# The last inverse transform of a spectral layer, summed partly inside the loop that mixes the modes

**Profiler page.** The page is one execution under the profiler, slowest core; times in us unless marked ns, Lnnn a source line. Parts: engine busy times, 40 slices in busy tenths (PEclk is TensorE's granted clock), DMA queues, the critical chain, the costliest instruction groups (busy, mean ns, idle before and its releaser), DMA issues.

```text
span 777.4 us, 16682 instructions; the slowest of 8 cores (764.9 to 777.4 us)
## 1 busy us (share of the span) xinstructions
PE 631.4 (81%) x7057; PEld 396.5 (51%) x7057; DVE 331.4 (43%) x524; ACT 278.6 (36%) x746; POOL 41.0 (5%) x31
## 2 busy tenths in 40 slices
PE   2898999999999999996999766756676665766668
PEld 1354778777477877774955332323233222322326
DVE  5589988777468887531722111111111111111113
ACT  0236745554165554531544322222222222122213
POOL 6232011000000000000000000000000000000000
PEclk9699999999999999998999977798889789698979
DMA  8863333453218224233999999999999999999952
GB/s 223 233 194 97 83 83 83 97 119 99 56 47 278 59 69 90 62 110 124 294 341 338 339 340 325 336 342 339 338 330 337 338 339 335 330 334 337 333 196 109
DMA packets 36545, 172.09 MB, mean 221 GB/s; under 512 B 4272, under 2 KB 13744, under 8 KB 17584
## 3 DMA queue, kind: packets, MB, share of 16 engines
q1 hardware_dynamic: 34880, 169.10, 68.6%
q10 hardware_dynamic: 1584, 1.83, 0.8%
HBM read 163.31 MB, written 6.55 MB: 218 GB/s over the span
## 4 chain that ended last, share of the span: by engine, by line
DMA 43%; PE 9%; ACT 0%; issue 0%; DVE 0%; SPq 0%; ACTq 0%; DVEq 0%
DMA weights<-wspec 22%; DMA pixels<-wspec 4%; DMA outer<-wspec 4%; DMA hat<-wspec 4%; DMA x<-wspec 4%; DMA xpad<-wspec 4%; PE l_ps L1452 3%; PE l_ps L1506 2%; PE l_ps L1426 1%; PE l_ps L1556 1%; PE l_ps L1464 1%; PE l_ps L1496 0%; PE l_ps L1491 0%; PE l_ps L1439 0%; PE l_ps L1433 0%
## 5 line engine op out<-in xcount | busy, mean ns | idle before, releaser
L1411 DVE COPY ys<-l_ps 128x256 f32<-128x256 f32 x128 | 54.4, 425 | 308.8 <-PE l_ps L1452 308.8
L1315 ACT ACTIVATE yt<-l_ps 64x32 f32<-64x32 f32 x256 | 49.3, 193 | 251.5 <-PE l_ps L1464 248.3
L371 ACT ACTIVATE samp<-turn_ps 128x512 f32<-128x512 f32 x156 | 86.5, 598 | 59.3 <-PE turn_ps L740 59.3
L569 DVE TENSOR_TENSOR outer<-rowh,hat 128x768 f32<-128x768 f32 (+1 forms) x116 | 92.8, 863 | 29.3 <-PE turn_ps L740 29.3
L1452 PE MATMUL l_ps<-weights,xs 128*16 128x256 f32 x800 | 63.4, 443 | 43.0 <-DMA weights<-wspec 42.9
L740 PEld LDWEIGHTS turn_ps<-table_ident,outer 128*128 128x128 f32 x624 | 71.4, 141 | 34.8 <-issue 21.2
L740 PE MATMUL turn_ps<-table_ident,outer 128*128 128x128 f32 x624 | 84.5, 275 | 2.1 <-ACT samp L371 2.1
L343 ACT ACTIVATE val<-v_ps 128x432 f32<-128x432 f32 (+1 forms) x86 | 43.0, 500 | 79.6 <-PE v_ps L694 77.5
L694 PE MATMUL v_ps<-samp,patch 64*64 64x144 f32 (+2 forms) x1928 | 66.9, 278 | 4.3 <-DVE val L524 2.6
L758 PE MATMUL conv_ps<-val,wcs 128*128 128x384 f32 (+1 forms) x192 | 67.9, 435 | 0.0
L694 PEld LDWEIGHTS v_ps<-samp,patch 64*64 64x64 f32 x1928 | 56.6, 133 | 15.9 <-ACT val L343 8.0
(11 more groups left out here) (129 smaller groups left out, 658.7 us busy)
## 6 DMA issues: line engine op xcount, KB each, us to landing
weights<-wspec SPq DMA_DIRECT2D x50, 1024.0 KB, 33.8
patch<-xn_scratch SPq DMA_DIRECT2D x72, 256.0 KB, 5.0
xpad<-wspec SPq DMA_DIRECT2D x16, 1024.0 KB, 33.7
pixels<-wspec SPq DMA_DIRECT2D x16, 1024.0 KB, 34.1
hat<-wspec SPq DMA_DIRECT2D x16, 1024.0 KB, 34.0
outer<-wspec SPq DMA_DIRECT2D x16, 1024.0 KB, 34.5
x<-wspec SPq DMA_DIRECT2D x14, 1024.0 KB, 34.6
pixels<-xq SPq DMA_DIRECT2D x16, 256.0 KB, 5.5
```

The lines of the kernel that those rows point to most:

```text
L371: act.activation(samp[:, :, 4 * k:4 * k + 4, 2 * (k % 3):2 * (k % 3) + W], turn_ps[bank(i, k)][:].rearrange("p (g r c) -> p g r c", g=DG, ...
L569: return dve.tensor_tensor(dst, rows[:, :, :, None].to_broadcast([128, n, WIN, WIN]), cols[:, :, None, :].to_broadcast([128, n, WIN, WIN]) ...
L1315: act.activation(dst, src, ACT.Identity).then_inc(s_ce, 1)
L1411: dve.tensor_copy(ys[n % 3][:].rearrange("p q o -> p (q o)"), m_ps[n % 3][:, 0:256]).then_inc(s_y, 1)
```

**Old kernel.**

| what | before |
|---|---|
| median of 3 runs | 774.24 us (772.27 to 774.87) |
| profiled execution | 779.22 us, span 777.4 us on the slowest core (core 6) |
| spans of the eight cores | 764.9 to 777.4 us |
| mean granted TensorE clock of the cores | 0.91 to 0.92 |
| busy over the span: PE, DVE, ACT | 81%, 43%, 36% |
| DMA, 700 to 720 us | 99% busy, 338 GB/s |
| DMA, 745 to 755 us | 44% busy, 181 GB/s |
| TensorE busy, 735 to 745 us | 4.52 of 10 us, clock 0.66 |
| last rows of the spectrum copied, first transposes of the inverse over ky | 762.65, 762.70 us |
| last addition | 774.31 to 775.00 us |

**Reference program.**

```python
# x: (8, 128, 64, 64); _gn is a group norm with 32 groups
x = x + deformable_conv(_gn(x), ...)          # layer 0: before the change, untouched by it
x = x + spectral_conv(_gn(x), w1, w2)         # layer 1: what the change is about

def spectral_conv(x):                         # x: (B, 128, 64, 64)
    xf = rfft2(x, norm='forward')
    top = einsum('bixy,ioxy->boxy', xf[:, :, :32, :32], w1)    # w: (128, 128, 32, 32) complex
    bot = einsum('bixy,ioxy->boxy', xf[:, :, -32:, :32], w2)
    out_fft = zeros((B, 128, 64, 33)); out_fft[:, :, :32, :32] = top; out_fft[:, :, -32:, :32] = bot
    return irfft2(out_fft, s=(64, 64), norm='forward')
```

**Patch.** The inverse over `ky` is split. The columns 0 to 27 (`KM`) are turned and summed inside the last twelve units of the mixing loop, one round of 512 pixels per unit (`FIRST` = 116), and added into the residual `xr`; their rows in `iw` for columns 28 to 31 are zero. Work for the last pair (turning and transforming its columns) moves to earlier units. The last 4 columns (`KL`) are gathered in `last`: four transposes, two copies of 256 columns, and then 16 matmuls of 32 partitions each (one for each quarter of partitions and each half of the columns) with a new table `iv`, loaded at the end of the loads. Their sums lie in eight PSUM banks. In four of them TensorE has first placed the sum so far by a matmul with the identity (`place_sum`), so that ScalarE can copy them out; to the other four VectorE adds the sum so far. The stores are eight of 256 KB as before, but each has two pieces of 256 numbers in each partition. The matmuls that only keep the clock up are narrower.

```diff
--- before.py
+++ after.py
@@ -1150,6 +1150,8 @@
 KX, KY = H, W // 2
+KL = 4
+KM = KY - KL
 MODES = 16
 RING = 17
@@ -1172,17 +1174,23 @@
     ih = np.zeros((KX, 2, H, 2))
     ih[:, 0, :, 0], ih[:, 1, :, 0], ih[:, 0, :, 1], ih[:, 1, :, 1] = np.cos(c), -np.sin(c), np.sin(c), np.cos(c)
-    iw = np.zeros((2, 2, KY, 2, W))
+    iw, iv = np.zeros((2, 2, KY, 2, W)), np.zeros((4, 4, 2, KL, 4, W))
     for n in range(KY):
         d = 2 * np.pi * n * w / W
         for i in range(2):
-            iw[i, 0, n, i] = np.cos(d) * (1 if n == 0 else 2)
-            iw[i, 1, n, i] = -np.sin(d) * (0 if n == 0 else 2)
-    f = lambda m: np.ascontiguousarray(m.reshape(128, 128).astype(np.float32))
-    return {"c_fw": f(fw), "c_fh": f(fh), "c_ih": f(ih), "c_iw": f(iw)}
-
-
-def build_l1(nc, x1, wspec, early, spare, s_w, tables, out):
+            if n < KM:
+                iw[i, 0, n, i] = np.cos(d) * (1 if n == 0 else 2)
+                iw[i, 1, n, i] = -np.sin(d) * (0 if n == 0 else 2)
+        for i in range(4):
+            if n >= KM:
+                iv[:, i, 0, n - KM, i], iv[:, i, 1, n - KM, i] = 2 * np.cos(d), -2 * np.sin(d)
+    f = lambda m: np.ascontiguousarray(m.reshape(128, -1).astype(np.float32))
+    return {"c_fw": f(fw), "c_fh": f(fh), "c_ih": f(ih), "c_iw": f(iw), "c_iv": f(iv)}
+def build_l1(nc, x1, wspec, c_iv, early, spare, s_w, tables, out):
@@ -1204,6 +1212,11 @@
         inverse = columns[:, 0]
+        rest = columns[:, 1].rearrange("p a k -> p (a k)")
+        last, iv = rest[:, 0:KL * HRI].rearrange("p (a k) -> p a k", k=KL), rest[:, KL * HRI:KL * HRI + 256]
+        turned = rest[:, KL * HRI + 256:KL * HRI + 768]
         xr = x1[0]
         xt, ct = spare[0:2], spare[2]
         yt, yk = [sb(f"yt{i}", [128, KX, 2, B]) for i in range(2)], sb("yk", [128, B, 128])
@@ -1217,7 +1230,12 @@
         banks = [ps(f"l1_ps{i}") for i in range(8)]
         xt_ps, w_ps, g_ps = banks[0:3], banks[3:7], banks[7]
         f_ps, k_ps, m_ps, y_ps, r_ps, z_ps, idle_ps = banks[0], banks[0], banks[2:5], (banks[1], banks[5]), banks[6][:, 0:128 * B], banks[6][:, 256:256 + 2 * HRI], banks[7]
-        t_ps, o_ps = banks[0:3], banks[3:7]
+        t_ps, o_ps, l_ps = banks[7], banks[0], (banks[1], banks[5])
+        q_ps = (banks[0], banks[7], banks[3], banks[6]), (banks[4], banks[2], banks[1], banks[5])
+        FIRST = NU * (PAIRS - 2) + 4
         s_xp, s_xt, s_w1, s_wc = sem("fw_image_turned"), sem("fw_image_copied"), sem("fw_columns"), [sem(f"fw_columns_copied{i}") for i in range(2)]
         s_bn, s_ag, s_mv, s_pg, s_fin, s_rt, s_root = sem("fw_measured"), sem("fw_aggregated"), sem("fw_statistics"), sem("fw_group"), sem("fw_final_step"), sem("fw_root"), sem("fw_exponent_set")
@@ -1225,8 +1243,15 @@
         s_ft, s_fe, s_fh, s_he = sem("mm_columns_turned"), sem("mm_columns_copied"), sem("mm_spectra"), sem("mm_spectra_scaled")
         s_c, s_ce, s_k, s_ke = sem("mm_channels_turned"), sem("mm_channels_copied"), sem("mm_modes_turned"), sem("mm_modes_copied")
         s_z, s_ze = sem("mm_rows"), sem("mm_rows_copied")
-        s_xr, s_tp, s_tc, s_o, s_oc, s_st = sem("in_residual_loaded"), sem("in_turned"), sem("in_turned_copied"), sem("in_columns"), sem("in_added"), sem("in_stored")
+        s_xr, s_tp, s_tc, s_o, s_oc = sem("in_residual_loaded"), sem("in_turned"), sem("in_turned_copied"), sem("in_columns"), sem("in_added")
+        s_iv, s_lt, s_lc, s_ld, s_lo = sem("last_table_loaded"), sem("last_turned"), sem("last_turned_copied"), sem("last_turned_copied_by_vector"), sem("last_columns")
+        s_la, s_lb, s_st = sem("last_added"), sem("last_copied"), sem("in_stored")
         block = ctx.enter_context(nc.Block())
+        def quarter(of, n):
+            half, r = divmod(n, 4)
+            return of[:, 2048 * half:2048 * (half + 1)].rearrange("p (i r f) -> p i r f", i=2, r=4)[:, :, r]
         def columns_of(b, q):
             return columns[:, b, 16 * q:16 * q + 16, :].rearrange("p a k -> p (a k)")
@@ -1254,10 +1279,11 @@
                 sp.wait_ge(s_mm, n - RING + 1)
                 sp.dma_start(ring[n % RING], wspec[n]).then_inc(s_w[n % RING], 16)
-            for q in range(NCH):
-                sp.wait_ge(s_oc, q + 1)
-                part = slice(512 * q, 512 * (q + 1))
-                sp.dma_start(out[:, part], xr[:, part]).then_inc(s_st, 16)
+            sp.wait_ge(s_ft, PAIRS)
+            sp.dma_start(iv, c_iv).then_inc(s_iv, 16)
+            for n in (0, 2, 1, 3, 4, 6, 5, 7):
+                sp.wait_ge(s_lb if n % 4 < 2 else s_la, n // 4 * 2 + n % 2 + 1)
+                sp.dma_start(quarter(out, n), quarter(xr, n)).then_inc(s_st, 16)
             sp.wait_ge(s_st, 16 * NCH)
         @block.gpsimd
@@ -1322,8 +1348,15 @@
             def rows_copied(y):
                 act.wait_ge(s_z, y + 1)
-                act.activation(inverse[:, :, 2 * y:2 * y + 2].rearrange("p a y -> p y a"),
+                dst = inverse[:, :, 2 * y:2 * y + 2] if 2 * y < KM else last[:, :, 2 * y - KM:2 * y - KM + 2]
+                act.activation(dst.rearrange("p a y -> p y a"),
                                z_ps.rearrange("p (y a) -> p y a", y=2), ACT.Identity).then_inc(s_ze, 1)
+            def rows_turned(n):
+                act.wait_ge(s_tp, n + 1)
+                if n >= 2:
+                    act.wait_ge(s_o, n - 1)
+                act.activation(xt[n % 2], t_ps[:], ACT.Identity).then_inc(s_tc, 1)
             columns_copied(0)
             act.wait_ge(s_rt, 1)
@@ -1337,20 +1370,22 @@
                         channels_copied(y - 1, NU - 1)
                     if u == 1 and y > 0:
                         modes_copied(y - 1)
-                    if u == 2 and y + 1 < PAIRS:
+                    if u == (2 if y + 2 < PAIRS else 1) and y + 1 < PAIRS:
                         columns_copied(y + 1)
                     if u == 3 and y > 0:
                         rows_copied(y - 1)
-                    if u == 5 and y + 1 < PAIRS:
+                    if u == (5 if y + 2 < PAIRS else 3) and y + 1 < PAIRS:
                         spectra_scaled(y + 1)
+                    if FIRST <= NU * y + u < FIRST + NCH:
+                        rows_turned(NU * y + u - FIRST)
             channels_copied(PAIRS - 1, NU - 1)
             modes_copied(PAIRS - 1)
             rows_copied(PAIRS - 1)
-            for n in range(NCH):
-                act.wait_ge(s_tp, n + 1)
-                if n >= 2:
-                    act.wait_ge(s_o, n - 1)
-                act.activation(xt[n % 2], t_ps[n % 3][:], ACT.Identity).then_inc(s_tc, 1)
+            act.wait_ge(s_lt, 1)
+            act.activation(turned[:, 0:256], l_ps[0][:, 0:256], ACT.Identity).then_inc(s_lc, 1)
+            for n in (0, 1, 4, 5):
+                act.wait_ge(s_lo, n + 1)
+                act.activation(quarter(xr, n), q_ps[n // 4][n % 4][:].rearrange("p (i f) -> p i f", i=2), ACT.Identity).then_inc(s_lb, 1)
         @block.vector
         def _(dve):
@@ -1405,16 +1440,24 @@
             dve.wait_ge(s_he, 3 * B)
             dve.tensor_tensor(xs[0][:, 0, 1, :, 0, 0], xs[0][:, 0, 1, :, 0, 0], shift[:], ALU.subtract).then_inc(s_dc, 1)
             for n in range(NU * PAIRS):
+                q = n - FIRST - 2
+                if 0 <= q < NCH:
+                    if q == 0:
+                        dve.wait_ge(s_xr, 16)
+                    dve.wait_ge(s_o, q + 1)
+                    part = xr[:, 512 * q:512 * (q + 1)]
+                    dve.tensor_tensor(part, o_ps[:], part, ALU.add).then_inc(s_oc, 1)
                 dve.wait_ge(s_mm, n + 1)
                 if n >= 3:
                     dve.wait_ge(s_c, n - 2)
                 dve.tensor_copy(ys[n % 3][:].rearrange("p q o -> p (q o)"), m_ps[n % 3][:, 0:256]).then_inc(s_y, 1)
-            for q in range(NCH):
-                if q == 0:
-                    dve.wait_ge(s_xr, 16)
-                dve.wait_ge(s_o, q + 1)
-                part = xr[:, 512 * q:512 * (q + 1)]
-                dve.tensor_tensor(part, o_ps[q % 4][:], part, ALU.add).then_inc(s_oc, 1)
+            dve.wait_ge(s_lt, 2)
+            dve.tensor_copy(turned[:, 256:512], l_ps[1][:, 0:256]).then_inc(s_ld, 1)
+            dve.wait_ge(s_oc, NCH)
+            for n in (2, 3, 6, 7):
+                dve.wait_ge(s_lo, n + 1)
+                part = quarter(xr, n)
+                dve.tensor_tensor(part, q_ps[n // 4][n % 4][:].rearrange("p (i f) -> p i f", i=2), part, ALU.add).then_inc(s_la, 1)
         @block.tensor
         def _(pe):
@@ -1484,16 +1527,49 @@
                 ins.then_inc(s_z, 1)
             def turn_rows(n):
-                if n >= 3:
-                    pe.wait_ge(s_tc, n - 2)
+                if n > 0:
+                    pe.wait_ge(s_tc, n)
+                else:
+                    pe.wait_ge(s_ze, KM // 2)
                 for m in range(4):
                     at = 4 * (4 * n + m)
-                    ins = pe.transpose(t_ps[n % 3][:, 128 * m:128 * m + 128], inverse[:, at:at + 4, :].rearrange("p a k -> p (a k)"), ident[:])
```

(76 more changed lines are left out.)

**After the run.** The kernel needs nearly the same time, 0.45% less.

| | before | after |
|---|---|---|
| median | 774.39 us | 769.81 us |
| profiled execution | 779.22 us | 770.51 us |
| spans of the eight cores | 764.9 to 777.4 us | 757.1 to 768.7 us |
| mean granted TensorE clock of the cores | 0.91 to 0.92 | 0.92 to 0.93 |
| TensorE, busy share of the span | 81% | 83% |

The ratio of after to before is 0.9955, with a 95% interval of 0.9938 to 0.9972: 2.2 to 4.8 us faster. The predicted time was 770.7 us.

The account below looks back on a forecast made before the run. DMA bounds the slowest core until its last weights arrive, then a TensorE, ScalarE and VectorE chain and the stores. About 4.5 us gained at the end, 1 us off for a late last mix: 774.2 - 3.5 = 770.7 us, range 767.2 to 774.2.

Parts of the forecast that it names:

- The inverse over ky goes; four turns, a copy, narrow matmuls and copies stay.: After the last mix: eight rounds leave the 15 us of inverse and stores; first quarter ready near 765, last near 767.5.
- the strongest way to a slower kernel: Narrow matmuls one after another, 5 us more than priced, and last mix delayed 2 us: end near 776; slower 0.08.
- Then the stores bind: 2.1 MB at 340 to 350 GB/s is 6 us.: At the end: stores take 6 us, last piece lands in up to 2 us more; end near 772.5 to 773.
- The last mix starts 1 us late.: In the loop's last slots: added work makes the last mix start late, 1 us taken off the gain.
- the turns and sums: In the loop: a turn (0.44) and sum (0.89) join a mix and channel turn, 2.8 us in 2.48 us slots.
- Stores in pieces of 1 KB cost some tenths.: At the end: stores in pieces of 1 KB instead of 2 KB may cost some tenths of a us more.
- the rounding: In the forecast's sum: said to hold the some tenths of a us that 1 KB store pieces may cost.

**Why the prediction was right.**

The prediction was 770.7 us and the kernel takes 769.81, against 774.39 before; the ratio is 0.9955 (0.9938 to 0.9972), so 2.2 to 4.8 us are gained, where 3.5 were forecast. The sum came out; two of its terms did so for another reason than the one given, the late last mix and the rate of the stores.

**The main cause** is that the sum over 28 of the 32 columns ky left the stretch behind the last weights. From the start of the last mix to the end of the span the eight cores took 20.0 to 21.4 us before and 15.6 to 15.8 after. With the same eight rounds put behind the loop this stretch was 31.3 to 32.7 us and the kernel took 788.62 us; with the rounds left out altogether it was 15.6 to 15.9, as with them inside the loop. So it is their place that pays. Where they now stand they do not hold back the last mix: with the rounds in the loop and without the placing matmuls it began 0.04 us after its last weights had landed, on all eight cores, as in the kernel before. Nor can they delay the weights, whose last load (for unit 127) waits only for the mix of unit 110, while the first round stands in unit 116.

**The inverse over ky goes; four turns, a copy, narrow matmuls and copies stay.** Right, and nearly to size. The four turns took 0.60 us (0.6 forecast), the copy 0.38 (0.4), and ScalarE and VectorE needed 2.06 and 2.48 us side by side, 0.52 and 0.62 us for each bank (0.6 to 0.7). The narrow matmuls were priced like mixes, 1.1 us for each half: all sixteen took 2.01 us. Had they run one after another at 0.43 us each (an estimate, half of a 512-column matmul with the identity, 0.86 us), it would have been 6.9 us, which was the strongest way to a slower kernel. By the Trainium skill (TensorEngine Tiling (Array Packing), Available Configurations) tiles of 32 rows by 128 columns form four independent tiles; the trace agrees, with 6.9 / 2.01 = 3.4 of them at work on average, by that estimate. The additions were forecast to end 10.1 us behind the start of the last mix and ended 9.7 behind it.

**Then the stores bind: 2.1 MB at 340 to 350 GB/s is 6 us.** Right that they bind, and shown. With all eight additions on VectorE and no preload, the additions ended 2.3 us later after the last mix, and the end of the span only 0.2 us later. The 2.10 MB went out at 330 to 349 GB/s with DMA full, and no engine computed in the last 5.9 us. That the rate fitted was partly luck: it was read from stores of 2 KB pieces with pauses between them, in slices of 0.7 us, and the full rate of such pieces turned out to be 376 to 382. The new stores have pieces of 1 KB, whose full rate happens to be about 342.

It also follows from the kernel with all additions on VectorE that the preload by TensorE and the copies by ScalarE are worth about 0.2 us at the end, and cost 0.5 to 0.6 us in the loop.

**The last mix starts 1 us late.** It starts late, but by 0.6 us and for another reason. The prediction blamed the turns and sums (2.8 us of work in slots of 2.48). They did hold back mixes, by up to 1.0 us three units before the last, but TensorE had caught up on all eight cores by the mix before the last. What held the last mix back were the placing matmuls, which the prediction did not price: the last mix began 3.07 to 3.08 us behind the mix before it on all eight cores, and 2.5 to 2.6 us, with a wait of 1.1 us for the weights, once the placing was taken out. That is 0.5 to 0.6 us.

**Stores in pieces of 1 KB cost some tenths.** With stores of one 2 KB piece in each partition the rate was 376 to 382 GB/s in place of 342, and the stretch behind the last mix fell from 15.7 to about 15.1 us. The term was real, 0.6 us. The prediction left it inside the rounding, and it did not add to the sum because the rate used for the stores was already that of the small pieces.

**What the prediction did not see** is the clock. Before, three of the eight cores came to the last mixes below full clock (0.73 from 735 to 750 us on core 3, with mixes of 1.91 us) and needed 20.5 to 21.4 us for the end instead of 20.0 to 20.3. After, the rounds fill TensorE's waits (16.1 of 17 us busy on core 1 from 735 to 752, clock 1.00), each of the last mixes takes 1.06 us on every core, and all ends are equal within 0.2 us. The two stretches, columns as above, core 3 before and core 1 after:

```profile
735.00:750.00 15.00, 11.01 (x106) 3.95 (x102) 2.12 (x5) 2.63 (x12) 0.00 (x0) 0.73 0.68 228
...
735.00:752.00 17.00, 16.11 (x167) 9.93 (x168) 5.31 (x10) 5.45 (x18) 0.00 (x0) 1.00 0.64 230
```

On the core that was slowest before, the clock was full at the end already, so this did not set the time of that execution.

One sum, in us: the end shorter by 4.5, of which 0.4 lies between the last mix and the first turn (5.1 in place of 5.5, where the matmuls that keep the clock up are narrower; that they are the cause was not tested alone); the last mix late by 0.6; so 3.9 net, inside the measured 2.2 to 4.8.

**What to carry to other kernels.**

Work behind the last transfer is paid in full, and work in the waits for transfers may cost nothing; so sum what is known early inside the loop and leave only what needs the last data. Then ask what binds the new, shorter end: here it was 2.1 MB of stores, after which splitting additions over two engines bought almost nothing and longer store pieces still bought 0.6 us. Helper work for the end (here the placing matmuls) is best kept out of the last slots of the loop, where it holds back the last step itself.

**What the runs showed of the hardware.**

- Full DMA is not one rate. Stores from SBUF to HBM in pieces of 1 KB ran at 330 to 349 GB/s and in pieces of 2 KB at 376 to 382, busy share 1.0 in both. By the traces' records one piece of 1 KB kept a DMA engine busy for 48 to 49 ns and one of 2 KB for 86 to 87, the latter in the kernel before as well. As an estimate from these two sizes, about 10 ns of each piece do not depend on its size. The Trainium skill (DMA: Bandwidth & Descriptors, Specifications) gives 512 B as the smallest transfer for line rate. Here pieces of 1 KB were still slower than pieces of 2 KB, and the measurement decides. The same section gives about 358 GB/s as the limit of HBM for one core, half of what two cores share; the 376 to 382 lie above it, but whether the core that shares the HBM was storing at the same moment was not controlled, so no run here tests that limit.
- An issue of a 256 KB store took SyncE 0.33 us at the median before, with waits between the stores, and 0.60 us when the stores came back to back (0.50 with pieces of 2 KB). Since DMA was full meanwhile, this alone says nothing of a limit.
- Eight narrow matmuls of 32 rows and 256 columns took 1.0 us in float32, as long as a mix of eight matmuls with 16 columns each (1.06).
- Behind TensorE's last matmul, at the end of the kernel, its granted clock fell from full to 0.50, the lower of its two levels (1.2 of 2.4 GHz). In the kernel before it was 0.73 on average from 735 to 750 us on core 3, where TensorE waited for weights between mixes, and a mix took 1.91 us there in place of 1.06.
- A load of 1 MB does not land at once: the sixteen parts of the last one landed over 10.4 us on core 6 of the kernel before, and the last two parts came 2.7 and 6.4 us after the fourteenth.
